# First layer: a second even head turned by a transfer, with other orders of work, loads and warm-up

## The chip, the cores and the metric

The kernel runs on one core of a Trainium2 chip. The metric is the device time in microseconds of one execution; several are made, and the median is told. Engines: PE is TensorE (matmuls, transposes), DVE is VectorE, ACT is ScalarE, POOL is GpSimd, SP is the engine that issues all transfers.

## The reference

Two attention layers run one after the other over 32 graphs of 256 nodes with 256 features each; each is followed by a residual sum and a normalisation. The inputs are `x` (32, 256, 256) in fp32 and `adj` (32, 256, 256), true or false.

```
# layer 0: 8 heads of 64
h      = layernorm(x) * gamma + beta
q,k,v  = split(h @ w_qkv.T)
scores = q k^T * 64^-0.5, -1e9 where neither adj nor the diagonal is set
out    = softmax(scores) v @ w_out.T + b_out
x      = layernorm(x + out)
# layer 1: 4 heads of 64, mask is adj alone
q,k,v  = x @ Wq, x @ Wk, x @ Wv
out    = softmax(masked q k^T * 64^-0.5) v @ Wo + bo
x      = layernorm(x + out)
```

## The kernel before, in words

Every fp32 factor of a product is kept as two fp16 parts, high and low, and each product is three fp16 matmuls (high x high, high x low, low x high) summed in PSUM. ScalarE makes the high part (a copy with rounding). VectorE or GpSimd makes the low part: the fp32 value minus the high part. GpSimd works in SBUF alone.

Work goes in iterations, one for each graph number j from -3 on, all engines running the same list of iterations, each with its own fixed order of steps (`iteration` in each engine's block). Steps of several graphs stand in one iteration. Semaphores alone tie the engines together. The steady iterations are a hardware loop over two graphs at a time; the first seven, the ones at the change of layer and the last ones are written out.

A graph has 4 pairs of heads in the first layer and 2 in the second. For pair p:

1. `queries_keys` (QK chunk): 12 matmuls of 256 columns into `work_ps`, ScalarE `high_part` (L793), VectorE `low_part` (L1004). A V chunk is 6 matmuls of 512 columns in the first layer. An OUT chunk is the output product of an earlier graph.
2. `scores` (L1307) into `score_ps`; VectorE `mask_pair` (L1143) adds the mask and finds the row minimum of the negated scores, `low_max`; ScalarE `exponentials` (L883) writes `prob`.
3. The probabilities must be turned (transposed) for the product with v. The odd head of each pair: ScalarE `odd_high` (L867), low part by GpSimd for pairs 1 and 3 (L706) and by VectorE for pairs 0 and 2 (L1129), then one transposing transfer `transpose_odd` (L537) into `oddT`. The even head: four fp32 transposes on TensorE, `transpose_even` (L1322), then `even_high` (L858) and `even_low` (L1121) read PSUM. The even head of pair 3 alone is "moved" (`MOVED = ((3,), ())`): `moved_high` (L849), `moved_low` on VectorE (L1113) and a transfer (L551) into `evenT`.
4. `values` (L1352 to L1355), two pairs after the scores: 24 matmuls of 64 or 65 columns. VectorE inverts the sums (L1155) and scales into `attn` (L1167).
5. ScalarE and GpSimd split `attn` (L839, L690), a transfer turns it, and the OUT chunk of a later iteration follows.

In between, GpSimd makes each graph's mask (L717, L723), the residual with its bias (L746), the scaled input of the next graphs (L668, L673) and four small operations for each normalisation (L649 to L657).

The start: `first_input` on VectorE normalises graph 0 and TensorE turns it itself. TensorE begins with 30 fp32 transposes of the identity (`warm_up`, L1403). All weights are loaded in a fixed order and split (ScalarE L923, VectorE L1104) between the steps of the first iterations; `split_after` says where. The end: the last graph's attention is turned on TensorE (`turn_last`, L1366), but its last odd head goes by a transfer.

## Time and profile before

| | |
|---|---|
| median of 3 runs | 948.5 us (948.09 to 949.95) |
| profiled execution | 949.48 us |
| its span, first to last instruction | 947.8 us |
| TensorE busy | 907.7 us (96%) |
| VectorE | 869.2 us (92%) |
| ScalarE | 835.9 us (88%) |
| GpSimd | 720.5 us (76%) |
| mean granted TensorE clock | 0.986 of full |

Busy times are for one execution. TensorE's matmuls overlap one another and their ends are modelled, so its share says that work was in flight, not that the array was at its peak; starts of matmuls are a better measure. Idle time of an engine that doesn't set the pace costs nothing.

### The profile page before, as it was taken

The numbers are of one execution on the slowest core, as the hardware profiler recorded it, in microseconds if no ns is written. First come the engines' busy times: TensorE is split into PE (matmuls) and PEld (weight loads), VectorE is DVE, ScalarE is ACT, GpSimd is POOL, SyncE is SP. The second block draws the span as 40 slices with busy tenths as digits, with TensorE's granted clock in tenths as the row PEclk, the third lists the DMA queues.
The fourth block names the chain that finished last, engine by engine and source line by source line (L and its number), as shares of the span: only waits on it lengthen the run. The fifth ranks groups of instructions, "written<-read, shape, count | busy, mean of one in ns | idle before, by whom it ended". The sixth has DMA issues, their size and how long they took to land. (4 is left out here: it accounts for less than half of the span.)

```text
span 947.8 us, 36994 instructions
## 1 busy us (share of the span) xinstructions
PE 907.7 (96%) x11822; PEld 717.8 (76%) x11822; DVE 869.2 (92%) x2963; ACT 835.9 (88%) x1800; POOL 720.5 (76%) x871
## 2 busy tenths in 40 slices
PE   7889999999999999999999999989999999999985
PEld 5567777777777777777777778778888888888863
DVE  4899999999999999999999999989999999999984
ACT  4788989998999899899989999888899999999973
POOL 4467777887777787778778776687788888888853
PEclk8999999999999999999999999999999999999996
DMA  7378776666666666666666676768767676767763
GB/s 200 76 126 130 127 128 134 127 132 130 134 127 136 130 133 125 135 133 130 133 130 133 125 135 125 116 124 121 145 139 151 139 151 143 148 144 146 150 122 84
DMA packets 443382, 125.53 MB, mean 132 GB/s; under 512 B 422080, under 2 KB 443072, under 8 KB 443328
## 3 DMA queue, kind: packets, MB, share of 16 engines
q1 hardware_dynamic: 443328, 124.84, 67.5%
q8 instruction: 30, 0.49, 0.2%
q14 instruction: 24, 0.20, 0.1%
HBM read 16.25 MB, written 8.39 MB: 26 GB/s over the span
## 5 line engine op out<-in xcount | busy, mean ns | idle before, releaser
L883 ACT ACTIVATE prob<-score_ps,low_max 128x256 f32<-128x256 f32 x768 | 312.9, 477 | 42.5 <-DVE low_max L1143 41.5
L1143 DVE CUSTOM_DVE_ANT_0 score_ps<-score_ps,mask 128x256 f32<-128x256 f32 x768 | 302.7, 457 | 19.1 <-issue 9.5
L1227 PE MATMUL work_ps<-hT,w_hi 128*128 128x256 f16 x1536 | 261.2, 274 | 4.8 <-DMA hT<-h_split 2.8
L1227 PE MATMUL work_ps<-hT,w_lo 128*128 128x256 f16 x768 | 210.5, 274 | 0.0
L690 POOL TENSOR_TENSOR attn_split<-attn,attn_split 128x512 f16<-128x512 f32 x95 | 114.4, 1204 | 70.0 <-ACT attn_split L839 69.3
L706 POOL TENSOR_TENSOR prob_split<-prob,prob_split 128x512 f16<-128x512 f32 x96 | 111.7, 1164 | 73.2 <-ACT prob_split L867 73.2
L1227 PEld LDWEIGHTS work_ps<-hT,w_hi 128*128 128x128 f16 x1536 | 143.3, 98 | 23.3 <-DVE y L1021 2.3
L1227 PE MATMUL work_ps<-wo_hi,attnT 128*128 128x256 f16 x768 | 138.6, 276 | 0.3 <-DVE qk_lo L1004 0.2
L1004 DVE SCALAR_TENSOR_TENSOR qk_lo<-work_ps,qk_hi 128x512 f16<-128x512 f32 x192 | 130.8, 681 | 8.3 <-ACT qk_hi L793 8.3
L1227 PE MATMUL work_ps<-w_hi,hT 128*128 128x512 f16 (+1 forms) x512 | 133.8, 326 | 0.0
L793 ACT ACTIVATE qk_hi<-work_ps 128x512 f16<-128x512 f32 x192 | 115.4, 602 | 10.6 <-PE work_ps L1227 10.2
L867 ACT ACTIVATE prob_split<-prob 128x512 f16<-128x512 f32 x192 | 122.2, 637 | 2.1
L717 POOL TENSOR_SCALAR mask<-adj_in 128x512 f32<-128x512 uint8 x64 | 123.3, 1926 | 0.0
L858 ACT ACTIVATE probT_hi<-probT_ps 128x512 f16<-128x512 f32 x160 | 95.2, 595 | 28.0 <-PE probT_ps L1322 26.8
L1322 PE MATMUL probT_ps<-ident,prob 128*128 128x128 f32 x640 | 105.1, 287 | 11.9 <-ACT prob L883 7.2
L1121 DVE TENSOR_TENSOR probT_lo<-probT_ps,probT_hi 128x512 f16<-128x512 f32 x160 | 109.4, 684 | 1.8 <-ACT probT_hi L858 1.8
L1143 DVE DVE_READ_ACCUMULATOR2_ANT low_max<- 128x1 f32 x768 | 109.8, 143 | 0.0
L1307 PE MATMUL score_ps<-qk_hi 64*128 64x256 f16 x768 | 106.6, 274 | 0.0
L1227 PE MATMUL work_ps<-wo_lo,attnT 128*128 128x256 f16 x384 | 105.8, 276 | 0.0
L1307 PE MATMUL score_ps<-qk_lo,qk_hi 64*128 64x256 f16 x768 | 104.6, 269 | 0.0
L1307 PE MATMUL score_ps<-qk_hi,qk_lo 64*128 64x256 f16 x768 | 104.6, 269 | 0.0
L1322 PEld LDWEIGHTS probT_ps<-ident,prob 128*128 128x128 f32 x640 | 67.5, 141 | 46.6 <-issue 38.9
(89 smaller groups left out, 2541.4 us busy)
## 6 DMA issues: line engine op xcount, KB each, us to landing
mid<-in_x SPq DMA_DIRECT2D x32, 256.0 KB, 2.8
out<-y_out SPq DMA_DIRECT2D x32, 256.0 KB, 2.4
adj_in<-in_adj SPq DMA_DIRECT2D x64, 64.0 KB, 2.1
oddT<-prob_split SPq DMA_TRANSPOSE x192, 3.1
attnT<-attn_split SPq DMA_TRANSPOSE x95, 3.2
mid<-in_wqkv SPq DMA_DIRECT2D x4, 256.0 KB, 6.2
hT<-h_split SPq DMA_TRANSPOSE x63, 3.1
mid<-in_wqkv SPq DMA_DIRECT2D x1, 512.0 KB, 7.8
```

The source lines that it names most:

```text
L690: nc.gpsimd.tensor_tensor(attn_split[b][:, :, 1, :], attn[b][:, :, :], attn_split[b][:, :, 0, :], ALU.subtract).then_inc(attn_lo_done, 1)
L706: nc.gpsimd.tensor_tensor(prob_split[p % 2][:, 1], prob[p % 2][1][:, :, :], prob_split[p % 2][:, 0], ALU.subtract).then_inc(odd_lo_done[p ...
L717: nc.gpsimd.tensor_scalar(mask[g.par][:, :, :], adj_in[g.par][:, :, :], BIG, BIG, ALU.mult, ALU.subtract).then_inc(mask_raw if g.layer is ...
L793: e = nc.scalar.activation(qk_hi[:, qk_place(g, c.index), :], ps[:, :], ACT.Copy, scale=1 / WSCALE)
L867: nc.scalar.activation(prob_split[p % 2][:, 0], prob[p % 2][1][:, :, :], ACT.Copy).then_inc(odd_hi_done, 1)
L883: e = nc.scalar.activation(prob[p % 2][b][:, qt, :], score_ps[p % 2][b][:, qt * NODES:(qt + 1) * NODES], ACT.Exp, bias=low_max[:, p % 2, b ...
L1004: e = nc.vector.scalar_tensor_tensor(out=qk_lo[:, qk_place(g, c.index), :], in0=ps[:, :], scalar=1 / WSCALE, in1=qk_hi[:, qk_place(g, c.in ...
L1121: nc.vector.tensor_tensor(probT_lo[p % 2][:, :, :], in_two(probT_ps), probT_hi[p % 2][:, :, :], ALU.subtract).then_inc(probT_lo_done, 1)
L1143: e = nc.vector.tensor_tensor_reduce(sc, sc, mask[g.par][:, qt, :], -SCALE, BIG, ALU.add, ALU.min, low_max[:, p % 2, b, qt:qt + 1])
L1227: m = nc.tensor.matmul(dst, a, b, start=n == 0, stop=n == len(mms) - 1)
L1307: m = nc.tensor.matmul(score_ps[p % 2][b][:, qt * NODES:(qt + 1) * NODES], q[rows, at, qt * P:(qt + 1) * P], k[rows, at, NODES:], start=n ...
L1322: m = nc.tensor.transpose(probT_ps[:, at:at + P], prob[p % 2][0][:, qt, kt * P:(kt + 1) * P], ident[:, :])
```

## The change

- `MOVED` gains pair 1 in the first layer: its even head is no longer turned on TensorE but split in SBUF and turned by a transfer. The low part of pair 1 is made by GpSimd (`moved_low`, in its block), that of pair 3 still by VectorE.
- The order of steps changes in the lists of all five engines and in both layers. In the first layer TensorE does QK chunks 1, 2 and 3 each after another scores or values step; GpSimd puts the bias sum before the attention split; VectorE puts even low parts after the next pair's mask; SP's list has the transfers in another order.
- In the second layer the low parts of pair 0, and the last normalisation of a pair, come in the next iteration of VectorE.
- The loads of queries and keys are cut in two: the columns of pair 0 first, with a semaphore of their own, then the second graph's input, then the rest. Pair 0's weights are split in the first iteration. The other pieces come one step earlier or later.
- `warm_up` uses fp16 matmuls of 512 columns on a tile of ones in place of fp32 transposes, 30 before the first turning, 4 after it (8 before).
- The last odd head of all is turned on TensorE (`turn_last_odd`), with ScalarE and VectorE reading it from PSUM; six matmuls (`keep_busy`) follow it. `last_block` uses other PSUM tiles.

```
-WARM_UP, WARM_AGAIN = 30, 8
-MOVED = ((3,), ())
+KEEP_BUSY = 6
+WARM_UP, WARM_AGAIN = 30, 4
+POOL_MOVED = (1,)
+MOVED = ((1, 3), ())
...
-        split_after = {(-2, 2): pieces[:2], (-2, 3): pieces[2:V_PIECE], (-1, 1): pieces[V_PIECE:OUT_PIECE],
-                       (-1, 3): pieces[OUT_PIECE:OUT_PIECE + 2],
-                       **{(j, 3): pieces[OUT_PIECE + 2 + j:OUT_PIECE + 3 + j] for j in range(3)}}
+        split_after = {(FIRST_J, 0): pieces[:1], (-2, 2): pieces[1:2], (-2, 3): pieces[2:V_PIECE],
+                       (-1, 1): pieces[V_PIECE:OUT_PIECE], (-1, 2): pieces[OUT_PIECE:OUT_PIECE + 1],
+                       **{(j, 3): pieces[OUT_PIECE + 1 + j:OUT_PIECE + 2 + j] for j in range(PEEL)}}
...
# SP, first layer
+                        transpose_odd(Graph(it, 0), p)
+                        if p == 2:
+                            transpose_attention(last, 1)
                         if p == 0:
                             if not it.fixed or it.j >= -1:
                                 load_input(Graph(it, 3))
-                        transpose_odd(Graph(it, 0), p)
                         if p == 2:
-                            transpose_attention(last, 1)
                             transpose_even(Graph(it, 0), p + 1)
                         if p == 0:
                             transpose_attention(last, 0)
+                            transpose_even(Graph(it, 0), p + 1)
                             load_adjacency(Graph(it, 2))
                         transpose_odd(Graph(it, 0), p + 1)
...
# SP, start
             load_input(Graph(iteration_of(0), 0))
-            load_input(Graph(iteration_of(0), 1))
...
+            load_queries_keys(0, P, first_weights_loaded)
+            load_input(Graph(iteration_of(0), 1))
+            load_queries_keys(P, LAYER0.inner, qk_weights_loaded)
...
# GpSimd
+            def moved_low(g, p):
+
+                if not g.live or p not in POOL_MOVED:
+                    return
+                k = g.which(p)
+                pool.wait_ge(even_hi_done[k], g.n + 1)
+                nc.gpsimd.tensor_tensor(even_split[k][:, 1], prob[p % 2][0][:, :, :], even_split[k][:, 0],
+                                        ALU.subtract).then_inc(even_lo_done[k], 1)
...
                 if it.layer is LAYER0:
+                    split_attention(last, 0)
                     input_statistics(after_next)
-                    split_attention(last, 0)
                     if after_next.live and after_next.layer is LAYER0:
                         affine(after_next)
+                    moved_low(Graph(it, 0), 1)
                     odd_low(Graph(it, 0), 1)
+                    split_input(after_next)
+                    add_bias(last)
                     finish_statistics(finished_graph(it))
-                    split_input(after_next)
                     split_attention(last, 1)
                     masks(it)
                     odd_low(Graph(it, 0), 3)
-                    add_bias(last)
...
# VectorE, second layer
                     if Graph(it, -1).layer is LAYER1:
+                        even_low(*pairs_back(it, p, 2))
+                        normalise_pair(*pairs_back(it, p + 1, 4))
                         low_parts(it, 2 * p - 2)
-                        odd_low(*pairs_back(it, p + 1, 2))
+                        odd_low(*pairs_back(it, p, 2))
+                    odd_low(*pairs_back(it, p + 1, 2))
                     mask_pair(Graph(it, 0), p)
...
# TensorE
+            def turn_last_odd(g, p):
+
+                pe.wait_ge(probs, g.head(2 * p) + 2)
+                for qt in range(NT):
+                    for kt in range(NT):
+                        m = nc.tensor.transpose(turned_odd()[:, qt, kt, :], prob[p % 2][1][:, qt, kt * P:(kt + 1) * P],
+                                                ident[:, :])
+                m.then_inc(last_odd_turned, 1)
+                keep_busy(KEEP_BUSY)
+
+            def keep_busy(count):
+
+                for _ in range(count):
+                    nc.tensor.matmul(score_ps[1][1][:, :], qk_hi[:, 0, 0:P], qk_hi[:, 0, :], start=True, stop=True)
...
                     for p in (0, 2):
                         scores(Graph(it, 0), p)
-                        transpose_even(*pairs_back(it, p + 1, 2))
+                        works(it, 2 * p)
                         values(*pairs_back(it, p, 2))
-                        works(it, 2 * p)
                         scores(Graph(it, 0), p + 1)
                         transpose_even(Graph(it, 0), p)
                         works(it, 2 * p + 1)
+                        transpose_even(Graph(it, 0), p + 1)
                         works(it, 2 * p + 2)
                         values(*pairs_back(it, p + 1, 2))
                         works(it, 2 * p + 3)
...
             def warm_up(count):
 
                 for _ in range(count):
-                    nc.tensor.transpose(value_ps[:, 0:P], ident[:, :], ident[:, :])
+                    nc.tensor.matmul(score_ps[1][1][:, :], qk_hi[:, 0, 0:P], qk_hi[:, 0, :], start=True, stop=True)
```

## Rows read from the trace of the kernel before

**Rows 1.** Windows: stretch; sum, busy us of PE, PEld, DVE, ACT, POOL; clock; DMA.
```profile
248.37:562.63 314.26, 310.99 (x4081) 241.18 (x4079) 296.51 (x1038) 291.71 (x630) 248.43 (x307) 1.00 0.67 131
689.54:897.24 207.70, 207.70 (x2817) 172.38 (x2815) 202.39 (x682) 191.81 (x419) 173.56 (x200) 1.00 0.70 146
```

**Rows 2.** One line (L717) in these stretches: count, ns, first and last start.
```profile
L717 POOL TENSOR_SCALAR mask<-adj_in x17: 1918/1924/1930, 248.4 to 544.5; 128x512 f32<-128x512 uint8 x17
L717 POOL TENSOR_SCALAR mask<-adj_in x22: 1920/1928/1940, 689.5 to 887.9; 128x512 f32<-128x512 uint8 x22
```

**Rows 3.** Timeline of PE, first layer: start us, us, engine, line, operation.
```profile
310.55 0.66 PE L1322 MATMUL probT_ps<-ident,prob 128*128 128x128 f32 x4
311.04 0.27 PE L1227 MATMUL work_ps<-wo_hi,attnT 128*128 128x256 f16 x1
...
313.66 0.19 PE L1352 MATMUL value_ps<-v_hi,evenT 128*128 128x65 f16 x1
...
323.05 0.19 PE L1352 MATMUL value_ps<-v_hi,probT_hi 128*128 128x65 f16 x1
```

**Rows 4.** Waits, 250 to 550 us: us in total, times, longest.
```profile
ACT prob L883 <- DVE low_max L1143: 20.8, 17, 1.5
```

**Rows 5.** Lines by form, 248.37 to 562.63 us: busy us, mean ns, idle before.
```profile
L1121 DVE TENSOR_TENSOR probT_lo<-probT_ps,probT_hi 128x512 f16<-128x512 f32 x51 | 35.0, 687 | 0.0
...
L858 ACT ACTIVATE probT_hi<-probT_ps 128x512 f16<-128x512 f32 x51 | 30.3, 593 | 0.0
...
L849 ACT ACTIVATE even_split<-prob 128x512 f16<-128x512 f32 x17 | 10.6, 622 | 0.0
```

**Rows 6.** Timeline of POOL, first layer; in brackets idle time and its releaser.
```profile
302.88 1.22 POOL L690 TENSOR_TENSOR attn_split<-attn,attn_split 128x512 f16<-128x512 f32 x1 [0.85 <-ACT attn_split L839]
...
308.15 1.16 POOL L706 TENSOR_TENSOR prob_split<-prob,prob_split 128x512 f16<-128x512 f32 x1 [1.36 <-ACT prob_split L867]
```

**Rows 7.** Timeline of the DMA queue, first layer: issue start, us of issue.
```profile
309.54 1.23 SPq L537 DMA_TRANSPOSE oddT<-prob_split  x1
...
317.94 1.24 SPq L537 DMA_TRANSPOSE oddT<-prob_split  x1
```

**Rows 8.** The page's DMA issues: count, median us from issue to landing.
```profile
oddT<-prob_split SPq DMA_TRANSPOSE x192, 3.1
```

**Rows 9.** Timelines of PE and DVE, start of the run.
```profile
1.89 5.98 PE L1403 MATMUL value_ps<-ident 128*128 128x128 f32 x30 [1.89 <-POOL v_hi L643]
...
13.64 0.61 PE L1227 MATMUL work_ps<-hT,w_hi 128*128 128x256 f16 x2 [0.73 <-DVE w_lo L1104]
14.05 0.42 PE L1227 MATMUL work_ps<-hT,w_lo 128*128 128x256 f16 x1
...
32.95 0.63 PE L1322 MATMUL probT_ps<-ident,prob 128*128 128x128 f32 x4 [2.03 <-DVE probT_lo L1121]
...
8.76 0.69 DVE L1075 TENSOR_TENSOR scaled<-normed,gamma_b 128x512 f32<-128x512 f32 x1 [1.62 <-DMA beta_b<-in_beta]
```

**Rows 10.** Windows at the start; clock, DMA share and GB/s come last.
```profile
2.00:8.00 6.00, 5.87 (x30) 5.63 (x30) 2.49 (x8) 0.09 (x1) 1.30 (x4) 1.00 0.65 190
...
17.00:18.00 1.00, 1.00 (x10) 0.76 (x7) 1.00 (x2) 0.02 (x1) 1.00 (x1) 0.87 1.07 341
```

**Rows 11.** Timelines of ACT, SP and DVE, end of the run.
```profile
928.96 0.59 ACT L858 ACTIVATE probT_hi<-probT_ps 128x512 f16<-128x512 f32 x1
...
929.12 2.19 SPq L537 DMA_TRANSPOSE oddT<-prob_split  x1
...
934.96 0.18 DVE L1155 RECIPROCAL inv_sum<-value_ps 128x4 f32<-128x4 f32 x1 [4.10 <-PE value_ps L1355]
```

**Rows 12.** Timelines of DVE and POOL in the second graph.
```profile
43.93 0.68 DVE L1113 TENSOR_TENSOR even_split<-prob,even_split 128x512 f16<-128x512 f32 x1
...
45.57 1.44 DVE L1104 SCALAR_TENSOR_TENSOR w_lo<-mid,w_hi 128x512 f16<-128x512 f32 x1
...
45.31 1.16 POOL L706 TENSOR_TENSOR prob_split<-prob,prob_split 128x512 f16<-128x512 f32 x1 [6.47 <-ACT prob_split L867]
```

More of the change, by code:

```diff
@@ L548, in transpose_even @@
                 if due(g.n):
[L549 removed]
+                    old = g.after(-1)
+                    sp.wait_ge(values_done, old.pair(MOVED[old.layer.index][k]) + 1)
                     sp.sem_inc(sp_passed, 1)
@@ L610, in iteration, with load_queries_keys @@
                     sp.wait_ge(weights_lo, len(pieces))
+            def load_queries_keys(first, last, loaded):
+                for k in range(2):
+                    rows = wqkv0[:, k * LAYER0.inner + first:k * LAYER0.inner + last]
+                    for e in range(ET):
+                        sp.dma_start(of_role(stage0, LAYER0, k)[:, e, first // P:last // P],
+                                     rows[e * P:(e + 1) * P].rearrange("p (r n) -> p r n", n=P)).then_inc(
+                                         loaded, DMA)
             load_input(Graph(iteration_of(0), 0))
-            load_input(Graph(iteration_of(0), 1))
             for b in range(2):
```

130 lines of the change are left out of this document (74 added, 56 removed).

## The prediction

> **What bounds the kernel now.** I read the busy time of each engine by stage first, then one graph of the first layer in order of time, then the start and the end. GpSimd makes one mask for each graph; its masks count 17 graphs from 248.4 us on and 22 from 689.5 on [rows 2]. So a graph of the first layer takes 314.26/17 = 18.49 us and one of the second 207.70/22 = 9.44 us [rows 1, 2]. TensorE is busy for 310.99 of the 314.26 and all of the 207.70 [rows 1]. Busy time can flatter it, since matmuls overlap, so look at the starts: four transposes start at 310.55 and the product behind them at 311.04, with no idle time shown ahead of either [rows 3]. The others have room in the first layer: per graph VectorE is busy 296.51/17 = 17.44 us, ScalarE 17.16, GpSimd 14.61, against 18.49 [rows 1]. TensorE sets the pace of both layers. Outside the steady part lie 949.48 - 32 x 18.49 - 32 x 9.44 = 56 us of filling, crossing over and draining; there waits decide.
>
> **First layer, pair 1's even head turned by a transfer.** TensorE loses four fp32 transposes a graph, and with them the time from their start to that of what follows, 311.04 - 310.55 = 0.49 us [rows 3]. Upper bound 0.49 us a graph; lower bound 0, where another engine takes over. The others, per graph:
> - ScalarE reads 512 columns from SBUF (622 ns) in place of PSUM (593 ns): 17.16 + 0.03 = 17.19 us. Its wait for masked scores is 20.8 us in 300 us, 1.3 a graph [rows 4, 5], which fills its 18.49.
> - VectorE loses a low half of 687 ns [rows 5]: 16.75 us.
> - GpSimd gains one as long as the odd one, 1.16 [rows 6]: 15.77 us.
> - The queue gains a ninth transpose beside four odd, one even, two of attention and one of the input. Issue is 1.23 us, landing 3.1 us behind its start [rows 7, 8]; nine issues are 11.1 of 18.0 us.
> All stay under 18.0, ScalarE the closest, with 0.8 us to spare. Are the blocks in time? Pair 1: its odd transfer is issued at 317.94, lands by 321.0 and is read from 323.05 [rows 3, 7, 8]. The added GpSimd piece ahead of it moves it by 1.16 at most: safe. Pair 3: its odd transfer is issued at 309.54, lands near 312.6 and is read from 313.66, 1.0 us later [rows 3, 7]. Two pieces come ahead of it on GpSimd, the moved low half (1.16) and the bias sum, moved forward (a wide sum of the same size, so 1.2). GpSimd idled 0.85 before the attention split and 1.36 before this odd half [rows 6], so it comes 2.4 - 2.2 = 0.2 us late; with a period 0.49 shorter, 0.7 of the 1.0 is used. Narrow, but it holds.
> I count 30 graphs (first and last are not bound by TensorE) and take nine tenths, 0.44 us each, because the cover for small waits gets thinner: **-13.2 us** (bounds 0 and -15.7).
>
> **Reordered queues.** Each engine's list is reordered in both layers, with the same instructions. In the second layer TensorE is never idle [rows 1], which excludes a gain. VectorE is busy 202.39 of 207.70 us there, 0.24 us of room a graph, and the low half of pair 0 is put off into the next iteration, where TensorE's values wait for it. Value 0, upper bound +10 (0.3 us for each of 32 graphs).
>
> **Start.** The first product starts at 13.64, released by a low half of the weights [rows 9]; all four loads of queries and keys had to land before. Now pair 0's weights come by themselves, ahead of the second input, and are split during the wait. Then the input's chain decides: VectorE waited 1.62 us for beta until 8.76 [rows 9], and beta is no longer issued behind the second input; the normalised input would be ready near 8.5. But the warm-up is now 30 matmuls of 512 columns. From 13.64 to 14.05 two of 256 columns start, 0.21 each, so 512 take 0.43 at half clock and half of that at full. The granted clock is 0.87 between 17 and 18 us, after 3.6 us of f16 matmuls [rows 9, 10]. With the same 3.6 us here, 8 matmuls run slow and 22 take 4.8 us: they end at 2.0 + 8.4 = 10.4, where the transposes end at 7.9. Turning (0.5), high half (0.6) and low half (0.7) follow: pair 0 at 12.3, 1.3 us earlier, and its 12 matmuls take 1.3 us less at full clock. Most of this is lost again, since pairs 1 to 3 wait for the other loads, which have four more issues ahead of them on a full DMA (share 1.07 [rows 10]), and for ScalarE, which waits for the second graph's input. I take -1. Further on, TensorE waited 2.03 us until 32.95 to turn pair 1 behind the low half of pair 0 [rows 9]; that turning is gone, and a product of the next graph fills the time: -2. Together **-3 us** (bounds +2 and -7).
> During the warm-up the clock column shows 1.00 [rows 10], but the 30 transposes take 5.98 us, 0.20 each, against 0.49/4 = 0.12 later [rows 3, 9]: that is the slower level. If the column were right, another kind of instruction would win nothing and the start would be 1 us less good. I go by the durations. The Trainium skill (TensorE: Matmul & The Clock Gate, Part 4) says that transpose mode does not count as TensorE activity for the clock; by that, these 5.98 us could never raise it and the matmuls can.
>
> **End.** The last odd head is turned by a transfer issued at 929.12, taking 2.19 us to issue behind the last store, and VectorE reads the finished values at 934.96 after 4.10 us idle; the product of the values itself took some 0.7 to 1.3, so it began near 934.0 [rows 11]. After the change TensorE turns it as soon as the probabilities are there, and ScalarE reads it right behind probT_hi. That started at 928.96 and comes 0.5 earlier, as the odd high half ahead of it is gone: high half until 929.6, low half until 930.2. The product starts 4 us earlier, and all behind it is serial: **-4 us** (bounds -2, if the columns run at half clock and ScalarE is held, and -6, if the six added matmuls keep the clock up).
>
> **Sum.** -13.2 + 0 - 3 - 4 = -20.2. The profiled execution took 949.48 us, so 929.3; the median of the runs, 948.5, is 0.1% lower, so about 928.5 us.
>
> **Rivals.**
> - *Another engine takes the pace* (0.18). ScalarE keeps more of its 1.3 us wait, the period is 18.24 and not 18.05: 30 x 0.19 = 5.7 us given back, plus 2 at the start: 936. For: 17.19 of 18.0. Against: its scores come sooner too.
> - *The second layer gives back* (0.09). 0.3 us a graph, 9.6 us: 938. For: VectorE's room of 0.24. Against: no wait of TensorE stands there.
> - *The warm-up doesn't do what it says* (0.05). The clock stays down: 30 x 0.43 = 12.9 us, so turning starts at 14.9 and not at 10.4: +4.5, 933. For: before, 30 transposes didn't raise it. Against: f16 matmuls did at 17 us.
> - *VectorE and GpSimd collide* (0.06, the slower side). A VectorE subtraction with both inputs in SBUF took 1.44 us from 45.57 on, with a GpSimd one running from 45.31 to 46.47; one at 43.93 took 0.68 [rows 12]. So the first waited until the other was through. VectorE has three such a graph (odd 0, odd 2, moved 3). With GpSimd busy 15.77 of 18.0 us each may lose up to 0.76: 16.75 + 2.3 = 19.05, 0.56 above today's period, 32 x 0.56 = +17.9, less 7 at the ends: 959. It makes the change slower from 18.49 + 7/32 - 16.75 = 1.96 us of collisions a graph on; up to 1.3 us they cost nothing. For: the added GpSimd piece. Against: each such piece starts right behind its ScalarE half, as now, where most of the three run free. The Trainium skill (SBUF — State Buffer, "Who interferes with whom") has it as an exclusive lock, held for a whole instruction, also against a VectorE instruction with two SBUF inputs; the 1.44 us agree.
>
> **Chances.** Forecast 0.60; rivals 0.18, 0.09, 0.05, 0.06; 0.02 for two at once. The forecast's own range is 922 to 935. With 936 and 938 inside, 921 to 941 leaves out the collision, mixtures and the far ends of the bounds, under 2 in 10. About 0.2% (2 us) can be told from no change. Faster: the first four, less 0.02 for the mixed ends, 0.90; same 0.03; slower 0.07.
>
> **What would show it.** Masks of the first layer 18.0 to 18.1 us apart, with TensorE still free of waits; ScalarE's wait for low_max 0.8 a graph; VectorE's two-input subtractions at 0.68 us (1.0 or more: collision); the second layer at 9.44; the first product at 12.3 with 0.11 us between matmuls of 256 columns; at the end VectorE's last reciprocal 4 us nearer to the last probabilities. A value product that waits for oddT in each graph, or a period above 18.3, would prove the forecast wrong.

## The result, and the profile after

The changed kernel takes 952.35 us (median of 20 runs, 948.73 to 955.11); the kernel before takes 948.37 in the runs beside them. The ratio is 1.0037 [1.0024, 1.0049]: slower by 0.37%, 3.5 us (the medians differ by 4.0), where 20 us less were forecast. The profiled execution took 951.58 us, its span is 949.9 (before: 949.48 and 947.8).

To see where it went, read in TensorE's timeline the start of each graph's first scores:

| us | before | after | forecast for the step |
|---|---|---|---|
| scores of graph 0 | 23.60 | 23.28 | -1 |
| scores of graph 1 | 44.11 | 41.38 | -3 in all |
| graph 1 to 8 | 133.0 | 132.5 | -3.1 |
| per graph, first layer (graphs 8 to 28) | 18.51 | 18.47 | 18.05 |
| graph 28 to 32 (into the second layer) | 71.0 | 74.9 | no change |
| per graph, second layer (36 to 60) | 9.47 | 9.69 | 9.44 |
| last scores to end of span | 26.4 | 26.0 | -4 |

The start up to graph 1 is as forecast (graph 0 came 0.3 us earlier and not 1). The first layer kept almost nothing of its 0.44 us a graph. The crossing between the layers costs 3.9 us more, the second layer 0.22 us for each graph, and the end hardly moved. Each figure comes from one profile; kernels that share the code of a step show how far it can be trusted: their periods agree within 0.05 us, the single steps lie up to 1.5 or even 3 us apart. The crossing of e5 to e8 and e11 is anywhere from 73.0 to 75.1.

Busy time of each engine in the two steady stretches of the changed kernel (columns as in [rows 1]):

```profile
core 0: us, PE busy (x) PEld busy (x) DVE busy (x) ACT busy (x) POOL busy (x), PEclk, DMA share, GB/s
250.00:550.00 300.00, 294.30 (x3837) 224.91 (x3833) 282.35 (x978) 278.46 (x601) 265.73 (x311) 1.00 0.73 145
690.00:890.00 200.00, 197.70 (x2657) 161.11 (x2653) 188.49 (x643) 184.28 (x393) 161.56 (x185) 1.00 0.68 142
```

TensorE has lost its cover in both: it now idles, 5.7 us in 300 and 2.3 in 200. In the second layer it was busy for all of [rows 1]. GpSimd went from some 79% [rows 1] to 89% of the first layer. The waits of the first stretch, changed kernel (engine and line, what it waited for, us in total, times, longest):

```profile
POOL scaled L688 <- ACT normed L833: 22.5, 17, 1.4
PEld value_ps L1420 <- issue: 12.8, 30, 0.8
ACT prob L919 <- DVE low_max L1191: 10.8, 17, 0.7
...
ACT normed L833 <- POOL x_stats_nmr L677: 4.9, 17, 0.3
...
PE value_ps L1420 <- DMA oddT<-prob_split: 4.5, 14, 0.5
```

"A value product that waits for oddT in each graph" was named as the proof against the forecast; here it stands, 14 times in 300 us. ScalarE's wait for low_max fell from 20.8 [rows 4] to 10.8: 0.66 us a graph, even less than the 0.8 expected, so ScalarE did keep up. The engine that waits longest is GpSimd, for ScalarE, and this is one graph of it in order of time (start, length, idle before and what ended it in brackets):

```profile
304.55 1.59 POOL L726 TENSOR_TENSOR prob_split<-prob,prob_split 128x512 f16<-128x512 f32 x1
306.11 1.16 POOL L710 TENSOR_TENSOR attn_split<-attn,attn_split 128x512 f16<-128x512 f32 x1
307.22 0.19 POOL L669 TENSOR_TENSOR x_stats_vpe<-x_stats_mv,eps_t 128x2 f32<-128x2 f32 x1
...
308.56 0.20 POOL L677 TENSOR_TENSOR x_stats_nmr<-x_stats_mr,minus_one 128x2 f32<-128x2 f32 x1
310.05 1.28 POOL L688 TENSOR_TENSOR scaled<-normed,gamma_b 128x512 f32<-128x512 f32 x1 [1.30 <-ACT normed L833]
...
312.64 1.16 POOL L735 TENSOR_TENSOR even_split<-prob,even_split 128x512 f16<-128x512 f32 x1
313.76 1.16 POOL L726 TENSOR_TENSOR prob_split<-prob,prob_split 128x512 f16<-128x512 f32 x1
...
317.22 0.65 POOL L669 TENSOR_TENSOR y_stats_vpe<-y_stats_mv,eps_t 128x2 f32<-128x2 f32 x1
```

VectorE's subtractions with both inputs in SBUF, beside the first and the last of these rows:

```profile
304.02 1.10 DVE L1157 TENSOR_TENSOR even_split<-prob,even_split 128x512 f16<-128x512 f32 x1
...
317.14 0.68 DVE L1177 TENSOR_TENSOR prob_split<-prob,prob_split 128x512 f16<-128x512 f32 x1
```

GpSimd runs back to back, but for the 1.30 us ahead of `scaled`. The two idle spells of before [rows 6] are gone. The 1.30 us are a round trip: GpSimd finishes the statistics at 308.76, ScalarE makes `normed` (1.09 us) from them, and GpSimd has only `scaled` to do next, which needs it. In the kernel before an attention half of 1.2 us stood between them. The change put it ahead. Add up a graph: 265.73/300 x 18.47 = 16.36 busy, 22.5/17 = 1.32 round trip, 0.17 behind the first mask operation, and seven gaps of 0.08 between dependent operations (as from 307.41 to the next start), 0.55: 18.4 of 18.47. GpSimd is full.

### The profile page after: what moved, and what is told of

Same layout as the page of the kernel before. It is cut to its first block and busy times, and to the rows that moved or that the text cites. A ratio compares the mean times of both kernels' runs of the same rounds, so it can differ in the third digit from the quotient of the medians.

```text
span 949.9 us, 36827 instructions
## 1 busy us (share of the span) xinstructions
PE 904.2 (95%) x11700; PEld 701.8 (74%) x11700; DVE 863.2 (91%) x2931; ACT 842.1 (89%) x1800; POOL 771.7 (81%) x904
## 5 line engine op out<-in xcount | busy, mean ns | idle before, releaser
L726 POOL TENSOR_TENSOR prob_split<-prob,prob_split 128x512 f16<-128x512 f32 x96 | 121.7, 1267 | 65.9 <-ACT prob_split L903 65.8
L1275 PEld LDWEIGHTS work_ps<-hT,w_hi 128*128 128x128 f16 x1536 | 140.7, 98 | 32.2 <-issue 14.4
L823 ACT ACTIVATE qk_hi<-work_ps 128x512 f16<-128x512 f32 x192 | 114.1, 594 | 25.9 <-PE work_ps L1275 22.6
L710 POOL TENSOR_TENSOR attn_split<-attn,attn_split 128x512 f16<-128x512 f32 x95 | 111.8, 1177 | 2.6 <-ACT attn_split L869 2.6
L1191 DVE DVE_READ_ACCUMULATOR2_ANT low_max<- 128x1 f32 x768 | 106.5, 139 | 0.0
L1370 PE MATMUL probT_ps<-ident,prob 128*128 128x128 f32 x512 | 84.5, 288 | 8.6 <-ACT prob L919 2.6
L1423 PE MATMUL value_ps<-v_hi,oddT 128*128 128x65 f16 x768 | 90.4, 194 | 0.0
L1420 PE MATMUL value_ps<-v_hi,oddT 128*128 128x65 f16 x768 | 90.4, 195 | 0.0
L1421 PE MATMUL value_ps<-v_lo,oddT 128*128 128x64 f16 x768 | 90.2, 194 | 0.0
```

The costliest lines, as they stand in the source:

```text
L710: nc.gpsimd.tensor_tensor(attn_split[b][:, :, 1, :], attn[b][:, :, :], attn_split[b][:, :, 0, :], ALU.subtract).then_inc(attn_lo_done, 1)
L726: nc.gpsimd.tensor_tensor(prob_split[p % 2][:, 1], prob[p % 2][1][:, :, :], prob_split[p % 2][:, 0], ALU.subtract).then_inc(odd_lo_done[p ...
L823: e = nc.scalar.activation(qk_hi[:, qk_place(g, c.index), :], ps[:, :], ACT.Copy, scale=1 / WSCALE)
L1191: e = nc.vector.tensor_tensor_reduce(sc, sc, mask[g.par][:, qt, :], -SCALE, BIG, ALU.add, ALU.min, low_max[:, p % 2, b, qt:qt + 1])
L1275: m = nc.tensor.matmul(dst, a, b, start=n == 0, stop=n == len(mms) - 1)
L1420: nc.tensor.matmul(dst, p_hi, v_head(ly, v_hi[g.par], kt, h, VW), start=kt == 0, stop=False)
```

## The experiments

"e" and "f" number them; each ratio is to the kernel before, with its 95% interval, and "period" is us per graph.

### The first layer

**e1**: GpSimd's statistics ahead of the attention half, as before.

```
                 if it.layer is LAYER0:
-                    split_attention(last, 0)
                     input_statistics(after_next)
+                    split_attention(last, 0)
```

> The changed kernel, with two steps of GpSimd's list in the first layer swapped back: the small input statistics come ahead of the first attention split, so that the split fills the time in which ScalarE makes normed. Theory A (GpSimd's own cycle sets the pace: in the changed kernel its operations stand one behind the other, with 1.3 us idle a graph for normed alone): the period of the first layer falls from 18.47 us to 18.0 to 18.1, where TensorE takes over, its idle time for normed goes, and the whole is 11 to 14 us shorter than the changed kernel (950.0 to 952): about 938. Theory B (the transfers' queue, or the latency from low part to values, sets the pace): the period stays above 18.35 and the time within 2 us of the changed kernel. Second layer 9.69 in both.

Measured 944.75 us, 0.9969 [0.9947, 0.9990]; first layer 18.08, the forecast's figure. The wait at the head of its list, and its busy times from 250 to 550 us (columns as above):

```profile
POOL scaled L688 <- ACT normed L833: 15.7, 17, 0.9
```

```profile
250.00:550.00 300.00, 298.33 (x3910) 230.01 (x3909) 281.10 (x992) 284.96 (x614) 267.57 (x315) 1.00 0.76 149
```

TensorE is busy for 298.33 of 300 us again. One swapped line gives back the whole of 0.39 us a graph. GpSimd's wait fell by the same 0.40 (from 1.32 to 15.7/17 = 0.92) and didn't vanish: with the half between, ScalarE comes to `normed` in its own time, and its wait for GpSimd's statistics, 4.9 us in the changed kernel, is gone. The time missed the expected 938, mainly since the graphs up to 8 gained only 0.3 us (132.2 from 1 to 8), and not 0.39 each, and the crossing 0.5. The second layer stays at 9.70, so this kernel's ratio holds both effects.

**f1**: the changed kernel with the adjacency load behind pair 1's odd transfer, not ahead of it, in SyncE's list.

```
                             transpose_even(Graph(it, 0), p + 1)
-                            load_adjacency(Graph(it, 2))
                         transpose_odd(Graph(it, 0), p + 1)
+                        if p == 0:
+                            load_adjacency(Graph(it, 2))
```

> The changed kernel with one edit in SyncE's first-layer list: the load of the adjacency is issued behind pair 1's odd transfer and not between pair 1's even and odd ones. In the changed kernel pair 1's odd half is ready at 314.9 us and its transfer is issued at 316.12, behind the even one (313.97) and the adjacency load (315.43); TensorE's second QK chunk takes 2.90 to 3.07 us there instead of 2.62. Theory C (TensorE waits for the pair 1 transfers, so 0.66 us less in front of the last one counts in full until the wait is gone): 18.47 falls to 18.05 to 18.25 us per graph, the kernel to 940 to 946. Theory A as it stood (GpSimd's own cycle sets 18.47, the transfers are late only as a consequence): 18.40 or more, 950 or later.

Measured 952.15 us, 1.0039 [1.0013, 1.0064]; 18.44. Pair 1's odd transfer left 0.5 us behind its low half, where it had been 1.2 in the changed kernel, TensorE's second QK chunk took 2.62 us again and its wait for oddT was gone. In place of it, in the waits of f1:

```profile
PEld probT_ps L1371 <- issue: 9.2, 16, 0.6
...
PE probT_ps L1371 <- ACT prob L920: 5.0, 17, 0.4
```

The wait moved from the values to the turning, and the period stayed. So TensorE's wait for the transfer was where the delay came out, not where it was made: GpSimd's cycle makes it.

**e12**: the changed kernel with pair 1's moved low half on VectorE, and **f3**, the same with e1's swap.

```
-POOL_MOVED = (1,)
+POOL_MOVED = ()
...
# VectorE
-                        if p == 2:
-                            moved_low(Graph(it, 0), p + 1)
+                        moved_low(Graph(it, 0), p + 1)
```

> The changed kernel with one edit: the low half of the moved pair 1 of the first layer is made by VectorE instead of GpSimd. Theory (GpSimd's cycle is full in the changed kernel, and TensorE waits for the transfers of its late halves): with one piece of 1.16 to 1.59 us fewer on GpSimd the first layer's graph falls from 18.47 to 18.05 to 18.15 us, as it did in e1, and the kernel takes 942 to 946. Rival (VectorE, busy 282 of 300 us, has no room for 0.68 to 1.1 us more per graph and takes the pace itself): 18.35 us or more per graph, 949 or later.

> e12 (the changed kernel with pair 1's moved low half on VectorE, 18.46 us per graph, no gain over the changed one although GpSimd has 1.16 us per graph less to do) with GpSimd's statistics of the input ahead of its attention half, as in e1. Theory (not GpSimd's load but the place of the statistics decides: the round trip over ScalarE's normalisation delays ScalarE and GpSimd, and with them pair 1's transfers): 18.05 to 18.15, the kernel 942 to 946 like e1. Rival (with the piece on VectorE, VectorE and the later even transfer hold the graph): 18.35 or more, 950 or later.

Measured 956.09 us, 1.0080 [1.0064, 1.0096], and 955.77, 1.0075 [1.0051, 1.0100]; 18.46 in both. Both theories missed, their rivals held: GpSimd has a piece of 1.16 us less to do and the graph is no shorter. This is no proof against e1's reading, since the piece did not vanish but went to a worse place. VectorE has it at the end of its list; in e12 its transfer left at 314.51 and the odd one, behind it and the load, at 316.66:

```profile
314.51 1.23 SPq L565 DMA_TRANSPOSE evenT<-even_split  x1
315.96 0.41 SPq L510 DMA_DIRECT2D adj_in<-in_adj  x1
316.66 1.25 SPq L550 DMA_TRANSPOSE oddT<-prob_split  x1
```

and the values wait for it (e12, TensorE):

```profile
320.07 0.20 PE L1419 MATMUL value_ps<-v_hi,evenT 128*128 128x65 f16 x1 [0.37 <-DMA oddT<-prob_split]
```

The two engines also collide more. GpSimd's pieces in the same 300 us, f3 (last figures: busy us, mean ns, idle before):

```profile
L726 POOL TENSOR_TENSOR prob_split<-prob,prob_split 128x512 f16<-128x512 f32 x33 | 50.9, 1541 | 17.5 <-ACT prob_split L903 16.0
L671 POOL TENSOR_TENSOR y_stats_rstd<-y_stats_vpe,minus_half 128x2 f32<-128x2 f32 x16 | 19.0, 1188 | 1.3
```

The odd halves take 1.54 us in the mean, where it was 1.39 in the changed kernel and 1.16 in before, and a tiny operation 1.19 instead of 0.70 (another tiny one, 0.66 in the changed kernel, is back at 0.20). GpSimd idles in f3 and TensorE still waits, so a second limit lies near 18.46, probably pair 1's late transfers; f3 with f1's edit would have told and was not run.

**e3, e4, e9, f2**: the kernel before, with pair 1 moved and nothing else. In e3 VectorE makes the low half, in e4 GpSimd; e9 is e3 with TensorE's new order, f2 is e3 with the late adjacency load.

```
-MOVED = ((3,), ())
+MOVED = ((1, 3), ())
...
# SyncE, pair 0's step
+                            transpose_even(Graph(it, 0), p + 1)
# VectorE, and moved_high likewise on ScalarE
-                        if p == 2:
-                            moved_low(Graph(it, 0), p + 1)
+                        moved_low(Graph(it, 0), p + 1)
```

> The kernel before with the second moved even head alone: pair 1 of the first layer is split in SBUF and turned by a transfer, its low half made by VectorE. Orders, loads, start, second layer and end are those of before. Theory A (the 0.49 us of TensorE are there to be had; GpSimd's load took them back in the changed kernel): first layer 18.0 to 18.2, the whole 10 to 15 us below the kernel before: 934 to 938. Theory B (the ninth transfer or the order takes them back whichever engine makes the half): 18.4 or more, 946 to 952.

> As the kernel with the second moved even head alone, but its low half is made by GpSimd, ahead of its odd half of pair 1. Orders otherwise as before, so the attention split still covers the way to ScalarE and back. Theory A (GpSimd is full only because of its 1.3 us idle for normed): 18.0 to 18.2, within 3 us of the one with VectorE: 934 to 940. Rival (GpSimd's added 1.16 us and its collisions with VectorE alone are too much): 18.3 to 18.8, 944 to 958, with GpSimd's or VectorE's subtractions longer than 1.16 or 0.68 us.

> The kernel before with pair 1 alone moved to the transfers (low half on VectorE), as in e3, which took 18.93 us per graph of the first layer against 18.51. Here TensorE's first-layer order is the changed kernel's as well: its works stand ahead of the values. Theory (e3 lost because TensorE, with one turning fewer, waits between scores and values for VectorE's attn of the pair before): with the works put between, the graph takes 18.3 to 18.5 us and the kernel 940 to 950. Rival (the loss is the later oddT, or VectorE's own cycle): it stays at 18.8 or more, about 960.

> The kernel before with pair 1 alone moved to the transfers (e3, 18.93 us per graph, against 18.51 before), with the load of the adjacency behind pair 1's odd transfer. Theory C (the added transfer and the load stand ahead of the odd one in SyncE's queue, and TensorE waits for it): 0.5 to 0.66 us less per graph than e3, 18.27 to 18.45, the kernel 941 to 948. Rival (the loss is in the order of ScalarE or VectorE, which makes the halves late): it stays above 18.7, 955 or later.

| | us | ratio | period |
|---|---|---|---|
| e3 | 963.14 | 1.0161 [1.0135, 1.0187] | 18.93 |
| e4 | 963.0 | 1.0159 [1.0135, 1.0183] | 19.07 |
| e9 | 957.56 | 1.0099 [1.0082, 1.0116] | 18.93 |
| f2 | 961.12 | 1.0138 [1.0112, 1.0164] | 18.93 |

TensorE's four transposes are gone and each graph takes 0.42 us more in e3. The theories of all four missed; e3 and e4 took even longer than their rivals said. The waits of e3:

```profile
ACT prob L886 <- DVE low_max L1146: 28.0, 32, 1.6
POOL attn_split L693 <- ACT attn_split L842: 27.0, 32, 1.4
...
DVE v_lo L1012 <- ACT v_hi L800: 8.5, 16, 0.5
DVE qk_lo L1007 <- ACT qk_hi L796: 6.7, 15, 0.5
PE value_ps L1354 <- DVE attn L1170: 4.7, 16, 0.4
```

ScalarE and VectorE wait for each other several times a graph. Moving TensorE's works (e9) or the load (f2) shifts TensorE's idle time from one product to another and leaves the period to a hundredth (e9's profile is 4 us shorter than e3's, 2.1 of it up to graph 8 and 1.5 from graph 28 to 36). So neither TensorE's order nor the place of that load makes the period, and the forecast's 0.49 us is worth nothing without new orders of the others. That it is the loop between ScalarE and VectorE is argued from these rows; no run took it away.

### The second layer

In the changed kernel the QK chunk ahead of the turning took 1.60 us instead of 1.31, since the turning waits for a half of VectorE (changed kernel, 690 to 890 us):

```profile
PEld probT_ps L1370 <- DVE probT_lo L1165: 8.2, 21, 0.4
ACT qk_hi L823 <- PE work_ps L1275: 7.4, 21, 0.4
```

VectorE now has `even_low` of the pair before behind the next `low_parts`, and that one waits for ScalarE, which waits for TensorE's QK chunk. **e2** puts it first again; **e10** adds TensorE's order of before (scores no longer between two QK chunks); **f4** is e10 with GpSimd's list of before, **f5** e10 with ScalarE's.

```
                     low_parts(it, 2 * p - 1)
+                    even_low(*pairs_back(it, p + 1, 2))
                     low_parts(it, 2 * p)
                     output_statistics(it, 2 * p - 1)
                     invert_sums(*pairs_back(it, p, 2))
-                    even_low(*pairs_back(it, p + 1, 2))
...
# e10, TensorE
                     works(it, 2 * p)
-                    scores(Graph(it, 0), p + 1)
                     works(it, 2 * p + 1)
+                    scores(Graph(it, 0), p + 1)
```

> The changed kernel, with one step of VectorE's list in the second layer moved: the low half of the turned even head of the last pair comes ahead of the low half of QK chunk 0, as in the kernel before. Theory A (TensorE waits 0.29 us a graph to turn the next even head until VectorE has read the last one, and VectorE does that behind the QK low half, which waits for ScalarE): the period of the second layer falls from 9.69 to 9.41 to 9.48, and the whole is 7 to 9 us shorter than the changed kernel: about 944. Theory B (TensorE's order, with scores between the QK chunks, is the cause, by the switch from products to scores of some 0.09 us): the period falls by less than 0.1. First layer 18.47 in both.

> The changed kernel with even_low ahead of low_parts in VectorE's second layer, as in e2 (9.586 us per graph there, against 9.694 without it and 9.47 before), and in addition TensorE's second-layer order of the kernel before. Theory: the other 0.11 us per graph is TensorE's new order, in which scores stand between two halves of the QK work: 9.47 to 9.50, so that the kernel is 2.5 to 3.5 us shorter than e2, 943.5 to 945. Rival (the rest lies in the orders of ScalarE or GpSimd): the graph stays at 9.57 or more, 947.

> e10 (the changed kernel with even_low first and TensorE's second-layer order of before, 9.599 us per graph of the second layer) with GpSimd's second-layer list of before too: the mask first. Theory: in e10 VectorE waits 0.5 us for the mask in every second graph (11 of 21) and TensorE's QK work takes 2.94 us instead of 2.72 in those; so the graph falls to 9.47 to 9.51 and the kernel is 2.5 to 4 us shorter than e10, 943 to 944.5. Rival (ScalarE's list): it stays at 9.57 or more.

> e10 with ScalarE's second-layer list of before, GpSimd's as changed. If GpSimd's mask is the cause of the last 0.12 us per graph, this stays at 9.57 or more and 947; if ScalarE's order is (the QK high half ahead of the input half and the second pair's odd half, a wait ACT qk_hi for PE work_ps of 9.2 us in 200 us), it falls to 9.47 to 9.51 and 943 to 944.5.

| | us | ratio | period, second layer |
|---|---|---|---|
| e2 | 947.08 | 0.9987 [0.9971, 1.0003] | 9.59 |
| e10 | 946.98 | 0.9991 [0.9977, 1.0004] | 9.60 |
| f4 | 949.84 | 1.0007 [0.9991, 1.0023] | 9.68 |
| f5 | 960.65 | 1.0119 [1.0094, 1.0145] | 10.08 |

No theory held in full: e2 gave half of what was expected, e10 and f4 nothing, and f5 lost 0.48 us a graph. `even_low` is half of the 0.22. TensorE's order is nothing: the 0.1 us that each scores between two chunks costs (a chunk took 1.40 where 1.31 is its own) does not show in the period. GpSimd's and ScalarE's old lists, each put alone among the new ones, made it worse. In f5 (waits, 690 to 890 us) TensorE waits for the residual sum:

```profile
PEld work_ps L1274 <- DVE y L1059: 8.3, 10, 0.8
```

**e5** takes e1's swap and all five second-layer lists of before (ScalarE's less one step that the new first-layer list already holds):

> The changed kernel with GpSimd's two steps swapped back as in the run with statistics first (its time 944.75 us, first layer 18.08 us a graph), and besides the second layer's lists of all five engines as in the kernel before. Theory A (the 0.22 us a graph lost in the second layer come from its new lists alone): period 9.45 to 9.48 in place of 9.70, some 28 graphs of it, so 6 to 7 us off: about 938; the crossing from the first layer's 29th to the 37th graph, 117 us in the changed kernel, returns to about 113.7. Theory B (the first layer's state, or something common to both layers, is the cause): the second layer stays above 9.6 and the time above 942.

Measured 938.96 us, 0.9889 [0.9864, 0.9914]; 18.09 and 9.50. Both layers are then as forecast, within 0.06; the crossing (graph 28 to 36) took 116.4, and did not return to 113.7. The other half of the second layer's loss lies in VectorE's or SyncE's list, or in the lists as a set; that stays open.

### Both ends

**e7** is e5 with the last odd head turned by the transfer as before, and so without the six matmuls too; **e6** is e5 without the six matmuls that follow the turning; **e8** is e5 with fp32 transposes as the warm-up (30 and 8), **e11** with 16 warm-up matmuls in place of 30. **f6** joins e11, e6 and the late adjacency load.

```
# e7: is_last_pair
-            return g.is_number(ALL - 1) and p == LAYER1.pairs - 1
+            return False
# e6
-KEEP_BUSY = 6
+KEEP_BUSY = 0
# e8
-WARM_UP, WARM_AGAIN = 30, 4
+WARM_UP, WARM_AGAIN = 30, 8
-                    nc.tensor.matmul(score_ps[1][1][:, :], qk_hi[:, 0, 0:P], qk_hi[:, 0, :], start=True, stop=True)
+                    nc.tensor.transpose(value_ps[:, 0:P], ident[:, :], ident[:, :])
# e11
-WARM_UP, WARM_AGAIN = 30, 4
+WARM_UP, WARM_AGAIN = 16, 4
```

> As the kernel with the second layer's lists of before, but the last odd head goes by a transfer as in the kernel before (nothing turned twice on TensorE, no added matmuls). Theory A (turning it on TensorE is worth 4 us as forecast, and the changed kernel hid that by its second-layer lists, which put off the last even head's low half): from the last scores to the end 26.4 us here, as in the kernel before, against 22 to 23 us in the kernel with TensorE turning it. Theory B (the gain was forecast wrongly: the product before it and the added matmuls take the place of the transfer): the two differ by less than 1.5 us.

> As the kernel with the second layer's lists of before, without the six matmuls after the last odd head's turning. Theory A (they stand ahead of the product of values of the pair before, in a chain where all is serial): the end is 0.6 to 1.3 us shorter. Theory B (they keep the clock at its upper level for the products behind): the end is 1 to 2 us longer, with a clock near 0.5 in the last stretch. Everything before the last scores is the same.

> As the kernel with the second layer's lists of before, but with the warm-up of before: 30 and 8 fp32 transposes. Theory A (transposes never raise the clock; matmuls do): the first QK products run at 0.21 us for 256 columns for 3 us or more, the first scores come 0 to 1.5 us later, as pairs 1 to 3 wait for VectorE anyway, and the whole is 0 to 1.5 us longer. Theory B (the clock was up in the warm-up of before, and fell in the gap behind it): with the gap now shorter by the earlier loads, the first products run at 0.11 us.

> e5 (the changed kernel with GpSimd's statistics first and the second layer's orders of before) with 16 warm-up matmuls instead of 30. Theory (the long warm-up delays the first turning of x, while the clock needs no more than this): the first QK starts at about 11.2 us at the full clock, the first scores at 22.5 to 23.0, and the kernel takes 935 to 938, 0 to 1.5 us less than e5. Rival (the clock falls in the gap behind the shorter warm-up, or has not risen): the QK matmuls of 256 columns take 0.2 us each, the first scores are at 23.5 or later.

> All that helped in one: the changed first layer with GpSimd's statistics first and the adjacency load behind pair 1's odd transfer, the second layer's lists of before, 16 warm-up matmuls, no matmuls at the end to keep the clock. Expected: first layer at 18.0 to 18.1 us per graph (TensorE has under 0.1 us of waits left in e1, so the later load gives at most 0.05 more), second at 9.47, 930 to 934 us. Rival: the late adjacency load makes GpSimd's mask late, 18.2 or more, 938.

| | us | ratio | scores of graph 0 | last scores to end |
|---|---|---|---|---|
| e5 | 938.96 | 0.9889 [0.9864, 0.9914] | 23.48 | 23.1 |
| e7 | 938.03 | 0.9880 [0.9858, 0.9902] | 23.11 | 25.7 |
| e6 | 935.55 | 0.9863 [0.9841, 0.9885] | 24.55 | 23.6 |
| e8 | 936.23 | 0.9856 [0.9833, 0.9879] | 22.86 | 22.4 |
| e11 | 933.86 | 0.9867 [0.9843, 0.9890] | 22.62 | 23.2 |
| f6 | 936.89 | 0.9865 [0.9841, 0.9889] | 23.56 | 22.3 |

Within this table the times of whole runs don't tell the kernels apart, their intervals overlap; the last two columns come from one profile each. e11's expectation held (scores at 22.62), and e8's second reading; e7's gap came out as in its theory, but see below; neither reading of e6 held, and f6 missed its 930 to 934. The six matmuls show no use, and no cost: with them 23.1 and 22.4 (e5, e8), without 23.6 and 22.3 (e6, f6).

e7 ends 2.6 us later than e5, but most of that is not the transfer. From VectorE's last reciprocal to the end (clock behind the five busy times; e7, e5, and e3, which also has the transfer):

```profile
920.88:934.20 13.32, 5.55 (x26) 3.87 (x26) 5.48 (x16) 1.97 (x5) 2.88 (x9) 0.63 0.18 60
922.94:934.20 11.26, 3.08 (x26) 2.44 (x26) 5.40 (x16) 2.72 (x6) 3.77 (x9) 0.85 0.21 71
945.90:957.20 11.30, 3.06 (x26) 2.52 (x26) 5.49 (x16) 2.48 (x6) 3.39 (x9) 0.76 0.20 70
```

The work is the same; e7 did its last output product in 5.1 us at a granted clock of 0.54, e5 and e3 in 2.8 us at 1.00, and that is 2.0 of the 2.6 us. The transfer itself does not bring it: with the last odd head by the transfer the end took 26.4, 25.7, 24.6, 24.6, 23.2 and 23.2 us (before, e7, e4, f2, e3, e9), with the turning on TensorE and `even_low` first 22.3 to 23.6 in eight kernels and 25.0 in f5. The last value product, the step that the forecast moved, starts 11.0 to 11.1 us behind the last scores with the transfer (12.0 in before, where the issue took 2.19 us and not 1.28), and 9.6 to 11.3 us in those eight. So the turning is worth about 0.6 us there by the means, 1.5 to 1.7 over the whole end, and not 4; how much of this the granted clock gives, which differs between kernels with the same end, stays open.

In the changed kernel the six matmuls did stand ahead of a ready product (TensorE, then VectorE):

```profile
931.15 0.60 PE L1370 MATMUL probT_ps<-ident,prob 128*128 128x128 f32 x4
932.03 1.46 PE L1389 MATMUL score_ps<-qk_hi 128*128 128x512 f16 x6
933.32 0.19 PE L1420 MATMUL value_ps<-v_hi,probT_hi 128*128 128x65 f16 x1
...
935.99 0.44 PE L1434 MATMUL score_ps<-ident,attn 128*128 128x128 f32 x2 [1.78 <-DVE attn L1215]
936.27 0.19 PE L1420 MATMUL value_ps<-v_hi,probT_hi 128*128 128x65 f16 x1
```

```profile
934.93 0.68 DVE L1169 TENSOR_TENSOR oddT<-score_ps,oddT 128x512 f16<-128x512 f32 x1
935.52 0.41 DVE L1215 TENSOR_TENSOR attn<-value_ps,inv_sum 128x256 f32<-128x256 f32 x1
```

The values of pair 0 start at 933.32. The last value product stands behind the turning of their `attn`, and VectorE makes that one only after both low halves of the last pair. With `even_low` first this is shorter: e2, one edit, ends 22.6 us behind its last scores, e10 22.4 and f4 23.4, while the changed kernel (26.0), e1 (25.8), e12 (26.2), f1 (26.8) and f3 (26.9), all with the new place, end as late as before. Between e1 and e2, 0.9 us of it stand ahead of the last value product; the rest lies behind it, where the clock was 0.54 between 927.5 and 935.0 us in e1 and 1.00 between 930 and 939 in e2.

The start of e8, with transposes as the warm-up (TensorE), and then its clock (the 1.00 behind the five busy times):

```profile
2.35 5.78 PE L1472 MATMUL value_ps<-ident 128*128 128x128 f32 x30 [2.35 <-POOL v_hi L665]
8.91 0.66 PE L1479 MATMUL probT_ps<-ident,h_in 128*128 128x128 f32 x4 [0.78 <-DVE h_in L1116]
9.40 1.04 PE L1472 MATMUL value_ps<-ident 128*128 128x128 f32 x8
11.22 0.38 PE L1276 MATMUL work_ps<-hT,w_hi 128*128 128x256 f16 x2 [0.78 <-DVE hT L1121]
11.44 0.27 PE L1276 MATMUL work_ps<-hT,w_lo 128*128 128x256 f16 x1
```

```profile
11.00:12.00 1.00, 0.78 (x8) 0.73 (x9) 0.36 (x2) 0.94 (x2) 0.69 (x3) 1.00 1.06 370
```

The first products run 0.11 us apart, the full clock of 2.4 GHz, 1.2 us earlier than in the changed kernel (12.46). The kernel before lost it at the same place; its timeline and its clock:

```profile
10.24 0.97 PE L1410 MATMUL probT_ps<-ident,h_in 128*128 128x128 f32 x4 [2.37 <-DVE h_in L1077]
11.00 1.91 PE L1403 MATMUL value_ps<-ident 128*128 128x128 f32 x8
```

```profile
10.00:11.00 1.00, 0.76 (x5) 0.76 (x5) 0.34 (x3) 0.00 (x0) 0.50 (x2) 0.72 1.06 309
11.00:12.00 1.00, 1.00 (x6) 1.00 (x6) 0.13 (x1) 0.60 (x1) 0.78 (x3) 0.50 1.08 366
```

It idled 2.37 us for `h_in`, and the clock stood at half, 1.2 GHz, from 11 us on. So the clock at the first product came from the loads and from VectorE's list (the second graph's statistics now come behind `h_in`), which bring `h_in` 1.3 us earlier and shorten the gap, and not from the kind of warm-up. The rest of the 2.7 us no run took apart; TensorE's new order with the old loads (e9) had its graph 1 at 42.77, e3 without that order at 43.80. A warm-up of 30 long matmuls even ends 1.4 us behind the ready input (10.35 against 8.91), and e11's 16 end in time: first product at 11.10. The scores of graph 1 came at 40.0 us in e11, 40.1 in e8 and 40.4 in f6, between 40.9 and 42.4 in the twelve kernels with the new start and 30 matmuls. The late load in f6 costs nothing and brings nothing (18.08, 9.48).

## Why the prediction was wrong, point by point

- **First layer, -13.2: wrong, +0.4 us a graph.** That TensorE set the pace, and 0.49 as the upper bound, hold: with the right order the graph took 18.08 (e1). The step that failed is GpSimd's line, 15.77 us, under "All stay under 18.0, ScalarE the closest". Measured is 16.36 of work, 0.6 more, mainly from collisions with VectorE (1.59 and 0.65 for pieces of 1.16 and 0.20); and the sum left out 1.3 us of round trip and some 0.7 of short gaps, which makes 18.4. The prediction took a busy share for room. e1 takes away 0.4 of the round trip and gets the forecast's period, f1 takes away TensorE's wait and gets nothing.
- **The margins of the odd transfers.** Pair 1 was called safe, since its half comes 1.16 us later at most. But its own even transfer and the adjacency load now stand ahead of it in the queue: it was issued 1.2 us behind its low half (316.12), where before it was 0.2, and the values waited for it. f1 shows that this did not set the period. GpSimd's list was worked through for pieces put ahead of an odd half, and not for what stood *between* statistics and `scaled` and was moved away. It read the two idle spells [rows 6] as free, without asking what else in that order waited.
- **Reordered queues, 0: wrong.** For the second layer the bound of +10 held (32 x 0.22 = 7.0), the value did not. That a TensorE without idle time excludes a gain was right (no kernel has less than 9.47); that the put-off halves cost nothing was a guess. The prediction looked at pair 0's half; e2 shows that the place of pair 1's costs 0.11 of the 0.22, and pair 0's was not tested alone.
- **Start, -3: right in size** (-2.7 at graph 1), and so were the end of the warm-up (10.35 for 10.4) and the first product (12.46 for 12.3); wrong in reason as to the kind of instruction. The prediction went by the durations against the clock column, and for most of the warm-up rightly: in before the first 24 transposes start 0.21 us apart, as the 8 at clock 0.50 do, and the trace holds no record of the clock before 7.0 us, where the column shows 1.00. But from 7.05 on they start 0.11 apart, in e8 from 7.09 on: the clock rose while nothing but transposes ran, and "the slower level" is not theirs by kind. Read against this, the Trainium skill (TensorE: Matmul & The Clock Gate, Part 4), by which transposes don't count as activity for the clock, is not borne out.
- **End, -4: about 1.5, and 0.4 in the changed kernel.** The step that failed is "The product starts 4 us earlier": the last value product also stands behind the previous pair's values, their `attn` and its turning, so it started 9.6 to 11.3 us behind the last scores with the old lists of the second layer or `even_low` first, and 12.3 in the changed kernel, for 12.0 in before. That this turning takes the transfer off the path is right. The new place of `even_low`, for which the prediction had no term at the end, took the gain back (e2 against the changed kernel), and the sum left out that the granted clock of the last stretch is worth 2 us, one way or the other.
- **The rivals.** "Another engine takes the pace" is what happened, but it was priced as ScalarE giving back 0.19 us a graph; it was GpSimd giving back 0.42. "The second layer gives back" happened too, 7 us for 9.6 forecast. "VectorE and GpSimd collide" was priced on VectorE's side. VectorE did lose, 1.10 us for its moved half in place of 0.68, but it had the room; the cost was on GpSimd, 0.6 us a graph. The chances gave 0.07 to slower because these were taken one by one; they came together. With e5, which undoes both, 939 was measured for 928.5 forecast.
- **30 graphs at the steady rate, and the crossing.** From graph 1 to 8 before took 133.0 us, e5 132.1: 0.9 less where seven times 0.44 were counted, so the gain per graph begins later than the sum had it. From graph 28 to 32 before took 71.0 us, the changed kernel 74.9, and e5, with the steady parts right, still 74.9. That is up to 4 us of the 10 between e5 and the forecast, in iterations that were taken at the steady rate; other kernels with e5's code there show 73.0 to 75.1, and for before there is one profile. The cause stays open.
- **The range** (921 to 941) took in the rivals at 936 and 938 singly. A first layer that gives back all of its 13 us, the second layer's loss and a lost end at once, each inside its own bounds, lay outside.

## What to carry to other kernels

For each engine add up one period as busy time plus the waits that its own order builds in: a result that goes to another engine and comes back costs its whole trip unless something stands between, and this was 1.3 us on an engine that looked 11% idle. When a change swaps an order, go through what each moved piece had been covering, not only what it delays. And where an idle product is moved by an edit but the period isn't, the limit is elsewhere: test engines by shortening their own cycle, one list at a time, since lists of several engines fit only as a set. Before a single profile is taken as the size of a step, look at the same step in other kernels that share its code: at the end of this one they lie 3 us apart.

## What the hardware showed

- GpSimd and VectorE hold each other up at the grain of a single operation, tiny ones too: a 128x2 operation of 0.20 us took 0.65 beside a VectorE subtraction with both inputs in SBUF, and an odd half 1.59 instead of 1.16. Either side can lose: VectorE's moved half, started beside GpSimd's mask and followed by its odd half, took 1.10 (mean) for 0.68, the one beside the tiny operation its usual 0.68. The Trainium skill (SBUF — State Buffer, "Who interferes with whom") has this as an exclusive lock between the two; the numbers agree.
- A round trip from GpSimd to ScalarE and back cost 1.3 us for a ScalarE step of 1.09 (changed kernel): each hand-over adds about 0.1.
- Transposes at the start raised and held TensorE's clock: in before and e8 the distance of their starts fell from 0.21 to 0.11 us within the 30, and in e8 the clock stood at 1.00 behind 30 and 8 more, with an idle gap of 0.78 us before the turning; in the kernel before it stood at 0.50 behind the same 30 and a gap of 2.37 us.
- The same last output product, with everything behind it, took 13.3 us where the clock was 0.54 during the product (e7), and 11.3 us where it was 1.00 (e3, e5).
